# Two PSUM banks shared over cross quads 4 to 7, one block of transposes two slots later, and the last batch's output in two parts

## The edit

1. In all batches but the last, cross quads 4 and 6 (counted from 0) use psO[1], which self attention no longer needs at that point of the turn. Each quad from 5 on waits for the copy of the quad two before it, not of the one before.
2. The transposes of cross quad 4 (and the copy to o2) go from slot 43 to slot 45 of each turn.
3. The last batch's reciprocals, difference, squares, norm and the first block of transposes are done for heads 0 to 11 in the turn of its cross attention and at the start of the last turn, and for heads 12 to 15 where all were done before. The check of the denominators comes behind the squares.
4. In the last turn, x2T is copied by ScalarE, statistics of the layer norms are taken block by block, and the output needs one operation per block behind the gelu instead of two. The matmuls without use stand between waits for the steps of VectorE and ScalarE instead of in one run of 36 and one of 14. At the start 16 such matmuls are issued, not 18.

```diff
+    PART_AT: int = -9
+    ATT2_FIRST: int = -1
...
-        self.CROSS_BACK = {8 * q + 11: q for q in range(QUADS2 - 1)}
+        self.CROSS_BACK = {8 * q + (13 if q == 4 else 11): q for q in range(QUADS2 - 1)}
...
-                    STATS3_AT=44, NORM3_AT=46)
+                    STATS3_AT=44, NORM3_AT=46, PART_AT=52)
+PLANS[B] = Plan(ATT2_FIRST=2)
+PART, REST = (0, 12), (12, H)
...
-            return q % 2 if b.n == B - 1 else 0
+            return q % 2 if b.n == B - 1 else int(q in (4, 6))
...
+            def rest_rms(b):
+                ms = ms2[:, :, REST[0]:H]
+                wait_rest(act, b, "o2_ms")
+                nc.scalar.activation(ms, ms, ACT.Ln, bias=RMS_EPS, scale=1.0 / DH).then_inc(sem["rms_ln"], 1)
+                wait_rest(act, b, "rms_ln")
+                nc.scalar.activation(ms, ms, ACT.Exp, scale=-0.5).then_inc(sem["rms_r"], 1)
+
+            def part_rms(b):
+
+                ms = ms2[:, :, 0:PART[1]]
+                rsqrt(b, ms, ms, 1.0 / DH, RMS_EPS, ("o2_ms", 0), "rms_ln", "rms_r")
...
-                        rms(T)
+                        (rest_rms if T.n == B - 1 else rms)(T)
+                    if X is not None and X.n == B - 1 and n == at.PART_AT + 9:
+                        part_rms(X)
+                    if T is not None and n == at.ATT2_FIRST:
+                        to_sbuf(T, "attT2", "attT2_sb", att_T, [0])
                     if T is not None and n == at.ATT2_AT:
-                        to_sbuf(T, "attT2", "attT2_sb", att_T)
+                        to_sbuf(T, "attT2", "attT2_sb", att_T, [1] if T.n == B - 1 else range(DC))
...
+                    if T is not None and T.n == B - 1 and n == at.X2T_AT:
+                        to_sbuf(T, "x2T", "x2T_sb", att_T)
...
+            def reciprocals_of(b, heads):
+                lo, hi = heads
+                wait(dve, b, "o2_sb", hi // 2 - 1)
+                v.reciprocal(rden2[:, :, lo:hi].rearrange("p a h j -> p a (h j)"), o2[:, :, 2 * lo:2 * hi, DH]
+                             ).then_inc(sem["rden2"], 1)
+                if heads is REST:
+                    wait_rest(dve, b, "rden2")
+                else:
+                    wait(dve, b, "rden2")
+                r = rden2[:, :, lo:hi]
+                v.tensor_tensor(r, r, lam_w[:, lo:hi].unsqueeze(1).broadcast_to((P, TB, hi - lo, 2)), ALU.mult
+                                ).then_inc(sem["rden2_lam"], 1)
+
+            def check_cross(b, heads):
+                lo, hi = heads
+                if heads is REST:
+                    wait(dve, b, "ok2_acc")
+                else:
+                    wait(dve, b.back(1), "ok2_acc")
+                dens, scratch = o2[:, :, 2 * lo:2 * hi, DH], ok_t.rearrange("p (a h) -> p a h", a=TB)[:, :, 2 * lo:2 * hi]
+                if heads is not REST:
+                    check_den(b, 2, dens, scratch)
+                    return
+                v.tensor_scalar(scratch, dens, DEN_LO, None, ALU.is_ge).then_inc(sem["ok2_lo"], 1)
+                wait_rest(dve, b, "ok2_lo")
+                v.scalar_tensor_tensor(scratch, dens, DEN_HI, scratch, ALU.is_le, ALU.mult,
+                                       accum_out=ok_n[:, 1:2]).then_inc(sem["ok2_cnt"], 1)
+                wait_rest(dve, b, "ok2_cnt")
+                v.tensor_tensor(ok_sum[:, 1:2], ok_sum[:, 1:2], ok_n[:, 1:2], ALU.add).then_inc(sem["ok2_acc"], 1)
+
+            def difference_of(b, heads):
+                lo, hi = heads
+                if heads is REST:
+                    wait_rest(dve, b, "rden2_lam")
+                else:
+                    wait(dve, b, "rden2_lam")
+                num = o2[:, :, 2 * lo:2 * hi, 0:DH]
+                v.tensor_tensor(num, num, rden2[:, :, lo:hi].rearrange("p a h j -> p a (h j)").unsqueeze(3)
+                                .broadcast_to((P, TB, 2 * (hi - lo), DH)), ALU.mult).then_inc(sem["o2_norm"], 1)
+                if heads is REST:
+                    wait_rest(dve, b, "o2_norm")
+                else:
+                    wait(dve, b, "o2_norm")
+                both = o2[:].rearrange("p a (h j) c -> p a h j c", j=2)[:, :, lo:hi]
+                v.tensor_tensor(by_head(att2[:], lo, hi), both[:, :, :, 0, 0:DH], both[:, :, :, 1, 0:DH], ALU.add
+                                ).then_inc(sem["o2_diff"], 1)
+
+            def by_head(rows, lo=0, hi=H):
+                return rows.rearrange("p a (h d) -> p a h d", d=DH)[:, :, lo:hi]
+
+            squares_sb = g_t.rearrange("p c (e d) -> p (c e) d", d=D)
...
+            def part_squares(b):
+
+                wait(dve, b, "o2_diff")
+                a4 = by_head(att2[:], *PART)
+                v.tensor_tensor(by_head(squares_sb, *PART), a4, a4, ALU.mult).then_inc(sem["o2_sq"], 1)
+                wait(dve, b, "o2_sq")
+                v.tensor_reduce(ms2[:, :, 0:PART[1]], by_head(squares_sb, *PART), AX.X, ALU.add).then_inc(sem["o2_ms"], 1)
+
+            def part_norm(b):
+                a4 = by_head(att2[:], *PART)
+                wait(dve, b, "rms_r")
+                v.tensor_tensor(a4, a4, ms2[:, :, 0:PART[1]].unsqueeze(3).broadcast_to((P, TB, PART[1], DH)), ALU.mult
+                                ).then_inc(sem["att2"], 1)
+
+            def rest_squares(b):
+                wait_rest(dve, b, "o2_diff")
+                a4 = by_head(att2[:], *REST)
+                v.tensor_tensor(by_head(squares_sb, *REST), a4, a4, ALU.mult).then_inc(sem["o2_sq"], 1)
+                wait_rest(dve, b, "o2_sq")
+                v.tensor_reduce(ms2[:, :, REST[0]:H], by_head(squares_sb, *REST), AX.X, ALU.add).then_inc(sem["o2_ms"], 1)
...
-                a4 = att2[:].rearrange("p a (h d) -> p a h d", d=DH)
-                wait(dve, b, "rms_r")
-                v.tensor_tensor(a4, a4, ms2.unsqueeze(3).broadcast_to((P, TB, H, DH)), ALU.mult
+                last = not b.exact and b.n == B - 1
+                lo = REST[0] if last else 0
+                a4 = by_head(att2[:], lo, H)
+                if last:
+                    wait_rest(dve, b, "rms_r")
+                else:
+                    wait(dve, b, "rms_r")
+                v.tensor_tensor(a4, a4, ms2[:, :, lo:H].unsqueeze(3).broadcast_to((P, TB, H - lo, DH)), ALU.mult
                                 ).then_inc(sem["att2"], 1)
...
+            def last_kept(b):
+
+                wait(dve, b, "keep")
+                for a in range(TB):
+                    v.tensor_scalar(y[:, a, :], y[:, a, :], keep[:, a:a + 1], None, ALU.mult).then_inc(sem["h_gs"], 1)
+
+            def last_output(b):
+                g4 = g_t.rearrange("p c (e d) -> p (c e) d", d=D)
+                for a in range(TB):
+                    wait(dve, b, "h_g", a // 2)
+                    wait(dve, b, "h_gs", a)
+                    v.scalar_tensor_tensor(y[:, a, :], g4[:, a, :], sel[:, a:a + 1], y[:, a, :], ALU.mult, ALU.add
+                                           ).then_inc(sem["y3"], 1)
+                    if a:
+                        layer_norm_block(b, y, ("y3", a - 1), 3, a - 1)
+                layer_norm_block(b, y, ("y3", TB - 1), 3, TB - 1)
+                layer_norm_aggr(b, 3)
...
+                    if T is not None and T.n == B - 1 and n == 0:
+                        part_norm(T)
...
                         second_residual(T, at.WO2_AT.index(n))
+                        if T.n == B - 1:
+                            for a in (2 * at.WO2_AT.index(n), 2 * at.WO2_AT.index(n) + 1):
+                                layer_norm_block(T, y, ("y2", a // 2), 2, a)
...
-                    if T is not None and n == at.LAST_BACK:
+                    if T is not None and T.n == B - 1 and n == at.LAST_BACK:
+                        reciprocals_of(T, REST)
+                        difference_of(T, REST)
+                        rest_squares(T)
+                        check_cross(T, REST)
+                    if T is not None and T.n < B - 1 and n == at.LAST_BACK:
                         cross_reciprocals(T)
...
+                    if X is not None and X.n == B - 1 and n == at.PART_AT:
+                        reciprocals_of(X, PART)
+                    if X is not None and X.n == B - 1 and n == at.PART_AT + 1:
+                        difference_of(X, PART)
+                    if X is not None and X.n == B - 1 and n == at.PART_AT + 3:
+                        part_squares(X)
+                    if X is not None and X.n == B - 1 and n == at.PART_AT + 5:
+                        check_cross(X, PART)
...
+                    if T is not None and T.n == B - 1 and n == at.SELECT_AT:
+                        last_kept(T)
+                        last_output(T)
...
+                        wait(pe, b.back(2), "oT2_sb", 6)
...
+                    elif q == 4:
+                        wait(pe, Batch(b.n + 1), "oT1_sb", QUADS1 - 1)
+                    elif q > 4:
+                        wait(pe, b, "oT2_sb", q - 2)
...
+            def busy_to_norm(b):
+
+                wait(pe, b, "o2_sb", QUADS2 - 1)
```

(98 more changed lines are left out.)

## The program it belongs to

```python
s1 = einsum('bhqd,bhkd->bhqk', q1, k1) * SCALE + attn_mask
s2 = einsum('bhqd,bhkd->bhqk', q2, k2) * SCALE + attn_mask
attn = softmax(s1) - lam * softmax(s2)
out = einsum('bhqk,bhkd->bhqd', attn, v)
out = out / sqrt(mean(out * out, axis=-1, keepdims=True) + 1e-5) * rms_scale * (1 - 0.8)
x = layernorm(x + out.reshape(b, s, 256) @ W_o)
top = top_k(einsum('bld,d->bl', x, w_router), 384)
x = layernorm(x + (x with its top rows replaced by gelu(rows @ w_block)))
```

## Where the time went without the edit

| | us |
|---|---|
| time, median of 3 runs (lowest, highest) | 1416.01 (1413.59, 1417.83) |
| the profiled execution: time | 1419.0 |
| the profiled execution: span | 1417.4 |
| TensorE matmul busy | 1200.8 (85%) |
| VectorE busy | 907.5 (64%) |
| ScalarE busy | 901.5 (64%) |
| GpSimd busy | 401.3 (28%) |
| mean granted TensorE clock | 0.956 of full |

### One profiled run, no edit

One profiled execution on the slowest core, in us unless ns is written; L12 is line 12 of the kernel. 1 busy time (PEld: TensorE's weight loads), 2 busy tenths in 40 slices (PEclk: granted clock), 3 DMA queues, 4 the chain that ended last, 5 costly groups with the idle time before them and its releaser, 6 DMA issues.

```text
span 1417.4 us, 21600 instructions
## 1 busy us (share of the span) xinstructions
PE 1200.8 (85%) x7680; PEld 504.8 (36%) x7680; DVE 907.5 (64%) x2388; ACT 901.5 (64%) x1023; POOL 401.3 (28%) x478
## 2 busy tenths in 40 slices
PE   9784889888998888889898888988888898989785
PEld 4433333324343343424333243433434243323223
DVE  5737454677567675757667675677756676647655
ACT  5453675685667757676666857568566766666661
POOL 6144113421253212612145212532026221300020
PEclk9896899999999999999999999999999999999896
DMA  6103475665747655485636757476554756689710
GB/s 185 35 1 89 116 174 149 146 184 137 168 127 160 183 134 141 120 209 126 171 105 148 196 129 183 133 161 165 149 141 130 185 135 164 185 206 238 268 46 17
DMA packets 104895, 206.86 MB, mean 146 GB/s; under 512 B 10384, under 2 KB 66320, under 8 KB 104784
## 3 DMA queue, kind: packets, MB, share of 16 engines
q1 hardware_dynamic: 103696, 201.51, 55.0%
q0 software_dynamic: 1088, 3.93, 0.7%
HBM read 184.43 MB, written 20.97 MB: 145 GB/s over the span
## 4 chain that ended last, share of the span: by engine, by line
PE 54%; DVE 22%; ACT 10%; issue 7%; DMA 5%; SPq 1%; POOL 0%; DVEq 0%; ACTq 0%
PE psM L1582 18%; PE psO L1740 11%; PE psM L1593 7%; PE psM L1653 6%; PE psS L1719 6%; ACT ex L845 4%; PE psO L1701 4%; ACT ex L837 3%; PE psS L1686 3%; DVE mask_t L1022 2%; DMA mask_t<-mask_dram 2%; DMA scratch<-stag 2%; DVE stag L1126 2%; ACT L801 1%; DVE work L1072 1%
## 5 line engine op out<-in xcount | busy, mean ns | idle before, releaser
L845 ACT ACTIVATE ex<-psS 128x1024 f32<-128x1024 f32 x512 | 507.9, 1025 | 284.5 <-PE psS L1719 283.0
L1740 PE MATMUL psO<-ex,vals 128*17 128x512 f32 x2048 | 280.9, 621 | 22.0 <-issue 8.6
L707 POOL TENSOR_SCALAR_AFFINE_SELECT ex<-ex 128x256 f32<-128x256 f32 (+1 forms) x224 | 111.6, 513 | 546.7 <-ACT ex L837 546.1
L1719 PE MATMUL psS<-q_st,k_st 64*128 64x512 f16 x1024 | 197.6, 397 | 39.1 <-ACT ex L845 37.2
L1022 DVE SCALAR_TENSOR_TENSOR mask_t<-mask_t 128x512 f32<-128x512 f32 x236 | 167.1, 710 | 58.8 <-DMA mask_t<-mask_dram 58.5
L837 ACT ACTIVATE ex<-psS 128x1024 f32<-128x1024 f32 x160 | 162.4, 1022 | 4.6 <-PE psS L1686 4.5
L1719 PEld LDWEIGHTS psS<-q_st,k_st 64*128 64x128 f16 x1024 | 46.2, 93 | 295.7 <-ACT ex L845 151.3
L1593 PE MATMUL psM<-ident,stag 128*128 128x128 f16 x1024 | 80.3, 231 | 59.6 <-DVE stag L1130 25.2
L1145 DVE CAST stag<-psM 128x512 f16<-128x512 f32 x64 | 44.1, 690 | 126.3 <-PE psM L1653 126.3
L1686 PE MATMUL psS<-q_st,k_st 128*128 128x384 f16 (+3 forms) x512 | 97.7, 305 | 25.5 <-ACT ex L837 17.5
L918 ACT ACTIVATE k_st<-psM 128x1024 f16<-128x1024 f16 x64 | 66.0, 1031 | 68.4 <-PE psM L1593 67.5
(11 more groups left out here) (150 smaller groups left out, 1767.5 us busy)
## 6 DMA issues: line engine op xcount, KB each, us to landing
mask_t<-mask_dram SPq DMA_DIRECT2D x236, 512.0 KB, 4.8
scratch<-stag SPq DMA_DIRECT2D x64, 256.0 KB, 3.3
k_st<-scratch SPq DMA_DIRECT2D x128, 128.0 KB, 6.2
q_st<-scratch SPq DMA_DIRECT2D x128, 128.0 KB, 4.0
q_st<-mask_dram SPq DMA_DIRECT2D x10, 512.0 KB, 7.5
k_st<-mask_dram SPq DMA_DIRECT2D x10, 512.0 KB, 5.5
xT<-xT_dram SPq DMA_DIRECT2D x8, 512.0 KB, 7.3
ctxT<-ctxT_dram SPq DMA_DIRECT2D x8, 512.0 KB, 5.1
```

The source lines that it names most:

```text
L707: nc.gpsimd.affine_select(out=view, in_=view, compare_op=ALU.is_ge, fill=0.0, base=0, pattern=[[0, view.shape[1]], [1, P]], channel_multip ...
L845: nc.scalar.activation(ex2(g), pair(b, 2, g)[:, :], ACT.Exp, scale=DH ** -0.5).then_inc(sem["exps2"], 1)
L1719: i = mm(pair(b, 2, n)[:, j * BANK:(j + 1) * BANK], k_st[rows, h, kb * P:(kb + 1) * P], q_st[rows, h, :], start=True, stop=True)
L1740: ins = mm(psO[cross_side(b, q)][32 * stream:32 * stream + VW, :], vals2[:, kb, 2 * q + hh, :], ex2(2 * i + hh)[:, j * BANK:(j + 1) * BANK ...
```

## A guess before measuring

TensorE was taken to pace full turns, every step to count in the last turn, ScalarE to pace the last cross attention. 10 + 13.0 + 0.5 - 1.5 = 22 us gained gave 1394 us, range 1386 to 1403.

## On the chip

The kernel now needs 0.83% less time.

The kernel after took 1402.3 us (median of 5 runs, 1401.63 to 1408.18), the kernel before beside it 1415.1 us (1412.29 to 1417.83). The ratio is 0.9917 with a 95% interval of 0.9898 to 0.9936: 11.7 us faster (9.1 to 14.4), where 22 were forecast. The profiled execution took 1402.3 us, its span was 1400.7 us, 16.7 less than the profiled one of before. The profiled execution of before (1419.0 us) lies 3.9 us above that median, the one of after lies on its own, so the pair of traces flatters the change by some 5 us.

A forecast was written before the change was run, and what follows sets the result against it.

The forecast's parts named there:

- moving the transposes of cross quad 4 from slot 43 to slot 45: Full turns: x1T copies should be done two slots later; of 15.7 us of waits, 8 us counted as gain.
- the second PSUM bank: Full turns: removes about half of the other waits, 8.2 us of attn @ v for the psO copy; 2 us counted.
- The forecast's own way to the other side: Moved transposes push psM order against q2 projection and VectorE's copies, 3 us in each of seven turns; ends near 1422 us.
- The last batch: Last turn, where nothing overlaps: 13.0 us gained, against 1.5 us back in the turn of the last cross attention.
- The cut of VectorE's chain to four heads: Last turn, last bank's copy to att2 transposes: four-head operations take about a quarter, check leaves the path; about 6.5 us.
- The step to the projection: Last turn: four transposes instead of eight save 1.0 of 1.97 us.
- Projections at a better clock: Last turn: TensorE no longer idles 2.68 us before the projections; 1.5 us together.
- Earlier statistics and ScalarE's copies: Last turn: earlier statistics and x2T copied by ScalarE give 1.2 us.
- The 0.5 us at the start: Start of the kernel: two start-up matmuls fewer give about 0.5 us.
- The 2.8 us behind the last gelu block: End of last turn: only two output operations and their statistics left behind the gelu; about 2.8 us go.
- The cost in the turn before: Last cross attention's turn, paced by ScalarE: two small ScalarE operations and some 9 us of VectorE work cost 1.5 us.

## Afterwards

### Why the prediction was wrong

- **Main cause.** The forecast counted 8 us for moving the transposes of cross quad 4 from slot 43 to slot 45 and 2 us for the second PSUM bank. On the chip the move costs and the bank pays: with the move alone undone the kernel took 1396.5 us, with the bank alone undone 1412.9 us, with both undone 1405.7 us, the whole change 1402.3 us. So the move costs 5.8 us (7.2 with one bank) and the bank gives 10.6 us (9.3 in slot 43). The 5.8 alone are barely clear of noise (0 to 10 us by the ratios), but the two traces show the move costing 6.8 us over six turns. Together they gave about 2.5 to 3.5 us instead of 10. The direction of the whole was forecast rightly, but for the full turns from the wrong half of the change.

- **The step that failed: two slots later the copies of x1T (transposed tokens, copied by VectorE out of both psM banks) are done, only part of the saved wait comes back as waits for exponentials or staged rows, and 8 of its 15.7 us are gained.** The wait did go: the longest was 2.62 us and is 0.80 now, 15.7 us in all became 4.8. TensorE and ScalarE were ahead by 2.9 us up to slot 48 of the turn. But the self transposes of slot 49 need rows that VectorE casts from GpSimd's products. VectorE reached these casts 3.8 us earlier in the turn that was read, beside the products, and the two took 2.61 us instead of 0.49; the transposes could start at 141.4 us of the turn instead of 143.0, in the mean of six turns only 0.4 us earlier. The wait in front of them grew from 0.72 to 3.24 us in every full turn. The forecast named such waits and let them take back about half. They took back more than all: over the run the move made the wait for x1T 10.9 us shorter and that for the staged rows 14.2 us longer (40.3 against 26.1 with the move alone undone).

- **What made it a loss.** During the wait of 3.24 us or just behind it the granted clock fell to 0.50 (1.2 GHz) in every full turn, as it did at the wait of 2.62 us that was taken out. In slot 43 that slow stretch lay ahead of the rows of slot 49, and TensorE was still there 0.72 us early. With slot 45 it lies behind them: the 16 transposes and the 8 matmuls of attn @ v take 1.75 and 1.71 us in the mean instead of 1.07 and 1.05. These 1.34 us less the 0.40 that the rows come earlier are 0.94 of the 1.05 us that a turn has lost by slot 50. Holding GpSimd's last two blocks back until the first rows are copied took the casts to 0.49 us, the wait to 0.72 us and the clock to 1.00 with slot 45, and slot 50 came 3.8 us earlier; then slot 45 (1400.4 us) was 10 us faster than slot 43 with the same hold (1410.8 us), where it had been 6 us slower. That shows the dependence. How much a turn could win in all is not shown, since the hold moves the collision to later casts (up to 1.38 us) in both kernels.

- **The forecast's own way to the other side** was the same move at 3 us a turn, because the moved transposes would push the order of the psM banks. The sign was right and the reason was not: the moved transposes waited less, and the turn lost 1.1 us behind other ones.

- **The bank was undersized.** The forecast took half of the 8.2 us of waits for the copy as removable and a quarter as gain. They fell to 0.9 us, and the larger part was in another line of the profile: attn @ v of quad 4 waited 1.3 us in each full turn under the name "issue", 8.6 us over the run. It is there in all kernels with one bank and gone in those with two. From slot 34 to slot 36 a turn takes 6.88 us with two banks and 7.90 with one.

- **The last batch, forecast at 12 us with the costs before it (13.0 less 1.5, and 0.5 at the start), gave 9.2 us (5.8 to 12.6)** with only it in place. The two traces give its parts, some 10 us together; no run undid one of them alone. The cut of VectorE's chain to four heads was right: 11.2 to 4.9 us from the last bank's copy to the transposes, 6.3 against 6.5. The step to the projection fell from 2.65 to 1.35 us, 1.3 against 1.0. Projections at a better clock were undersized: 5.60 to 3.72 us and 5.38 to 3.69, 3.6 us against 1.5, with the granted clock at 1.00 instead of 0.66 and 0.68. Whether the shorter chain or the new places of the matmuls without use did that, no run tells. Earlier statistics and ScalarE's copies gave about 1.0 of 1.2. The 0.5 us at the start are not shown: the first exponential of cross attention came at 146.8 us before and between 145.9 and 148.5 us in the kernels with the same new start.

- **The 2.8 us behind the last gelu block did not come.** The gelu ends at 1387.34 now, but the ranking chain of VectorE gives keep at 1388.15, and four products with keep (1.14 us) come before the first output row at 1389.24. From the start of the last gelu block to the step behind the statistics it took 5.48 us before and takes 5.80. The forecast had left out the other input of the output rows, which had been ready just in time before (keep at 1403.85, gelu at 1404.46) and fell behind once the projection was faster.

- **The cost in the turn before.** The twelve heads' work delayed the last but one copy of the bank by some 3 us; ScalarE stood idle 2.42 us there instead of 0.55, and from the first exponential of that turn to the last mask reduction it took 95.4 us instead of 93.4. Against 1.5 us forecast that is right in kind.

```profile
1358.32 0.68 DVE L1194 COPY oT<-psO 128x512 f32<-128x512 f32 x1
1359.06 0.42 PEld L1730 LDWEIGHTS psM<-ident,oT 128*128 128x128 f32 x4 [2.73 <-DVE oT L1194]
...
1360.08 1.94 ACT L858 ACTIVATE ex<-psS 128x1024 f32<-128x1024 f32 x2 [2.42 <-PE psS L1857]
```

These are rows of the kernel after: VectorE, busy with mask reductions and with the squares and the check of the twelve heads, copies the bank at 1358.32, the transposes start behind it, and the next scores and exponentials behind those.

### What to carry to other kernels

A wait that is taken out is worth only what is left of it at the next point where another engine's work is needed: follow both chains to that point before counting it, and see what the engine that is now early will run beside. Look also at what stands behind a wait: here the slow stretch behind a wait of some 3 us cost nothing that showed while slack followed it, and 1.3 us a turn once work on the path did. And look at the waits that the profile calls "issue" in front of the first user of a buffer: undoing the buffer alone tells whether they are waits for it.

### What the runs showed of the hardware

VectorE's cast of 128x256 elements from f32 to f16 in SBUF took 0.28 to 0.29 us alone and 1.34 to 1.35 us beside GpSimd's products, in all twelve casts of block 0 in the full turns of the kernel after. In the same kernel the mask reduction at 930.71 took 1.07 us beside products and the one at 935.70, without one, 0.69; the cast out of PSUM at 929.37 kept 0.69 us beside a product. The Trainium skill, "SBUF — State Buffer", section "Who interferes with whom", says that a cast in a two-port mode and GpSimd take the pair of ports they share by turns, each for a whole instruction. The trace agrees: the second of the two casts at 931.71 ended at 934.32, 0.15 us after the product that had started before it (932.86, 1.31 us).

At the waits of 3.24 us without a matmul TensorE's granted clock fell from 1.00 to 0.50, during the wait or within 1.6 us behind it, in 12 of 12 full turns (slot 45, one and two banks, no hold). At those of 2.62 us it did so in 23 of 24 (the kernel before, and slot 43 with one bank, with two, and with the hold). Behind the waits of 0.72 us in slot 49 it stayed at 1.00 over transposes and matmuls in 24 of 24 turns.
